# Router scores from normalised rows, the modulation folded into the score weights, and SP's issues reordered

## The chip, the cores and the metric

The kernel runs on one core of a Trainium2 chip. The metric is the time of one execution on the device in microseconds, taken as the median of several runs. The engines are PE (TensorE), DVE (VectorE), ACT (ScalarE), POOL (GpSimd) and SP (SyncE, which here issues nearly all DMAs). Instructions of different engines are ordered by semaphores only.

## The reference

The input is x, 8 batches of 256 rows of 128 numbers. Each batch has a vector c that gives six modulation vectors of 128: mod = silu(c) @ wmod, read as shift and scale for attention (SA, CA), gate (GA), and the same three for the feed-forward part (SB, CB, GB). CA and CB are used as 1 + scale. What matters here:

```
h      = layernorm(x) * (1 + CA) + SA                    # per batch vectors
scores = relu(h @ modr_w1 + modr_b1) @ modr_w2 + modr_b2 # one number per row
top128 = the 128 rows of each batch with the highest scores, kept in row order
w      = softmax(their scores)
tok    = h[top128];  n1 = layernorm(tok); mixing block on n1; tok += attn
n2     = layernorm(tok); top 2 of 8 experts, each 128 -> 512 -> 128 with gelu; tok += moe
h'     = h with the chosen rows replaced by tok * w
x1     = x + gate(GA) * h'
out    = x1 + gate(GB) * fp4_ffn(layernorm(x1) * (1 + CB) + SB)   # 128 -> 352 -> 128
```

## The kernel before

Every engine runs a list of steps, written out by hand as PE_ORDER, DVE_ORDER, ACT_ORDER and POOL_ORDER. `down.0.2-3` is the step `down` with the numbers 0 and 2, then 0 and 3. An engine does its list strictly in that order, and inside a step it waits for the semaphores that the step needs. A wait therefore holds all that is behind it in the same list. The batches form three groups: group 0 is batches 0 and 1, group 1 is 2 and 3, group 2 is 4 to 7.

**First stage, per group.** x rows land in `hx`. DVE takes mean and variance (`lnA.g.0` statistics of the tiles, `lnA.g.1` their joining, `lnA.g.2` the epsilon), POOL takes the inverse root (`rsh`). `lnB` (L935) computes (x - mean) * (1 + CA) and `lnC` (L943) the product with the inverse root plus SA, four tiles of 128x128 in a step. PE transposes (`hT`), multiplies with modr_w1 (`hr`), with modr_w2 (`srow`), and turns the score rows into columns (`scol`); ACT copies each of them from PSUM to SBUF. `mod` is the product for all six vectors, and `modh` is the product for the batches 0 and 1, repeated over the partitions, which ACT copies to `mod_r` (L672, L673). `wT`, `wbc` and `wM` prepare a small folded weight of the mixing block.

**The sort.** DVE (`eq`, L955) and ACT (`sign`, L709) compare each score with all of its batch, `rank` makes the mask (L964), PE's `place` counts, `pl` and `pos` give each row its place: chosen rows to places 0 to 127, the others to 128 to 255. For half 0 of group 0, PE permutes the rows directly (`perm`, copied by ACT at L719). All other rows go by DRAM: POOL's `scatter` (L593) writes a row of 257 numbers (h, its index, x) to `rows_dram`, and SP loads the sorted rows (`load_sorted`, L520) to `sorted_s`, as `hp` and `xp`.

**Second stage, per group.** `n1A`, `n1B`, `n1c`, `n1`: layer norm and transpose. `inproj`, `tanh`, `u`, `yA`, `yB`, `mix`, `attn`: the mixing block. `n2A` to `n2`: second norm; L883 is the shift that `n1B` and `n2B` compute. `logits`, `lgA`, `expl`, `lgB`, `gateT`, `bias2`: the expert gates. `smA`, `expc`, `smB`, `soft`, `smD`: the softmax of the scores.

**Experts.** For each chunk of batches, PE does `up` (to one of two PSUM banks), ACT does `gelu`, PE does `down` into the one PSUM bank `down_ps`, two steps for an expert where a chunk has two batches. DVE (`acc`, L1162) or ACT and POOL (`wg`, `ag`) add the weighted result to the rows, and only then may the next expert's `down` write the bank. Five further PSUM banks (`aux_ps`) are used in turn by all other PE steps.

**Last stage, per unit** (two halves of each group): `fin.u.0` (L1183, L1188) multiplies with the gate, `fin.u.1` (L1194) adds x, then norm and modulation, FP4 quantisation of rows and weights (`fmx` to `fqb`, `wmx` to `wqb`), `gu`, `gact`, `hg`, `hh`, again quantisation, `dn`, `yo`, and an indirect store per half batch.

**Spares.** `spare.n.k` is n matmuls of 128x512 bf16 that nobody reads. They fill waits of PE.

**The queue of SP.** It issues the loads of x and small weights, then the first half of the modulation (store to `mod_dram`, wait, and a load that repeats it over the partitions into `mod_r`), the 16 expert weight loads, the sorted rows of groups 0 and 1, then the second half of the modulation (store at L527, load at L529, 2 MB) and the sorted rows of group 2. The second half is made ready by POOL's `mod.0.1` (L600 to L611).

## Time and profile before

| what | value |
|---|---|
| runs | 229.69, 228.89, 232.57 us; median 229.69 |
| the profiled execution | 229.84 us, of which the span of the profile is 228.1 us |
| PE busy | 208.1 us, 91% of the span |
| DVE busy | 171.8 us, 75% |
| ACT busy | 138.8 us, 61% |
| POOL busy | 91.1 us, 40% |
| mean granted clock of PE | 0.983 |

The span runs from the first to the last instruction of the profile; what lies around it is the rest of the execution's time. A busy share is an average over stages with different limits. PE's busy time contains the spare matmuls. L1307 and L1310 are the helpers through which every matmul and every transpose goes, so these are told apart by the tiles that they write and read. L868, L873, L877 are the three parts of every layer norm's moments, L883 the shift. In the rows below, a time in brackets is how long the engine stood idle just before, and what ended that.

### The profile page before, as it was taken

The numbers are of one execution on the slowest core, as the hardware profiler recorded it, in microseconds if no ns is written. First come the engines' busy times: TensorE is split into PE (matmuls) and PEld (weight loads), VectorE is DVE, ScalarE is ACT, GpSimd is POOL, SyncE is SP. The second block draws the span as 40 slices with busy tenths as digits, with TensorE's granted clock in tenths as the row PEclk, the third lists the DMA queues.
The fourth block names the chain that finished last, engine by engine and source line by source line (L and its number), as shares of the span: only waits on it lengthen the run. The fifth ranks groups of instructions, "written<-read, shape, count | busy, mean of one in ns | idle before, by whom it ended". The sixth has DMA issues, their size and how long they took to land.

```text
span 228.1 us, 4464 instructions
## 1 busy us (share of the span) xinstructions
PE 208.1 (91%) x1375; PEld 170.8 (75%) x1379; DVE 171.8 (75%) x596; ACT 138.8 (61%) x374; POOL 91.1 (40%) x116
## 2 busy tenths in 40 slices
PE   2898999996999899999999999999999999899671
PEld 1254475766999788788798889898998998798451
DVE  3759997859694866888969938886259999966981
ACT  2262575795586847765797446729466579756420
POOL 7278564100568431304110351400330444885763
PEclk9999999997999999999999999999999999999996
DMA  5699835560014600000000000000000000100011
GB/s 160 191 319 357 317 128 152 181 240 0 0 48 141 178 9 0 1 0 3 1 3 0 0 0 3 0 0 3 3 0 0 3 23 3 36 12 27 23 35 35
DMA packets 11686, 15.03 MB, mean 66 GB/s; under 512 B 1440, under 2 KB 7560, under 8 KB 11664
## 3 DMA queue, kind: packets, MB, share of 16 engines
q1 hardware_dynamic: 10384, 11.60, 16.1%
q0 software_dynamic: 1280, 3.16, 3.9%
q8 instruction: 11, 0.18, 0.3%
q14 instruction: 11, 0.09, 0.1%
HBM read 11.58 MB, written 3.18 MB: 65 GB/s over the span
## 4 chain that ended last, share of the span: by engine, by line
PE 64%; DVE 12%; DMA 8%; issue 5%; POOL 4%; ACT 3%; SPq 1%; POOLq 1%; DVEq 0%; ACTq 0%
PE down_ps L1307 23%; PE up_ps L1307 23%; PE aux_ps L1307 15%; PE aux_ps L1310 4%; DMA mod_r<-mod_dram 4%; DMA hx<-x_dram 2%; POOL out_dram L650 2%; DMA rows_dram<-hx,row_to 1%; DVE qa L1260 1%; ACT h1T L799 1%; POOL rstd L578 1%; DVE hx L935 1%; DVE stats L868 1%; ACT hh L709 1%; DMA mod_dram<-h1T 1%
## 5 line engine op out<-in xcount | busy, mean ns | idle before, releaser
L799 ACT ACTIVATE h1T<-up_ps,par 128x256 f32<-128x256 f32 (+1 forms) x160 | 57.5, 431 | 32.5 <-PE up_ps L1307 26.3
L1307 PE MATMUL down_ps<-w_s,h1T 128*128 128x128 f32 x512 | 65.8, 279 | 2.1 <-DVE acc L1162 1.2
L1307 PEld LDWEIGHTS down_ps<-w_s,h1T 128*128 128x128 f32 x512 | 63.5, 196 | 5.4 <-issue 3.9
L1307 PE MATMUL up_ps<-n2T,w_s 128*128 128x256 f32 (+1 forms) x320 | 64.2, 341 | 0.4 <-ACT h1T L799 0.3
L1307 PEld LDWEIGHTS up_ps<-n2T,w_s 128*128 128x128 f32 x320 | 49.5, 191 | 6.5 <-issue 2.5
L578 POOL TENSOR_TENSOR rstd<-veps,half_pow 128x2 f32<-128x2 f32 (+3 forms) x17 | 14.5, 854 | 55.4 <-DVE veps L877 55.4
L1260 DVE SCALAR_TENSOR_TENSOR qa<-qb,qa 128x704 f32<-128x704 f32 (+5 forms) x40 | 26.1, 677 | 3.3 <-ACT qb L663 3.2
L1162 DVE SCALAR_TENSOR_TENSOR acc<-down_ps,gate,acc 128x128 f32<-128x128 f32 x40 | 12.8, 344 | 11.7 <-PE down_ps L1307 10.0
L1307 PE MATMUL aux_ps<-w_guT,h2T 128*128 128x352 f32 x64 | 20.9, 459 | 0.0
L1307 PE MATMUL up_ps<-upper,ones_b 128*128 128x512 bf16 x70 | 18.7, 380 | 0.4 <-issue 0.3
L629 POOL TENSOR_TENSOR acc<-acc,weigh 128x256 f32<-128x256 f32 x12 | 9.6, 802 | 23.4 <-ACT weigh L748 23.4
L593 POOL DMA_INDIRECT rows_dram<-hx,row_to x16 | 16.3, 1021 | 6.3 <-issue 3.9
L467 POOL TENSOR_TENSOR hq<-qa,q_sc 128x704 f32<-128x704 f32 x7 | 10.0, 1426 | 17.9 <-DVE qa L1260 17.9
L1307 PEld LDWEIGHTS aux_ps<-w_dnT,wmod_s 128*128 128x128 f32 (+1 forms) x96 | 11.6, 191 | 4.7 <-issue 4.2
L1307 PE MATMUL aux_ps<-w_dnT,wmod_s 128*128 128x128 f32 (+1 forms) x96 | 12.5, 277 | 2.6 <-ACT wmod_s L846 2.5
L1307 PEld LDWEIGHTS aux_ps<-w_guT,h2T 128*128 128x128 f32 x64 | 11.5, 191 | 4.4
L663 ACT ACTIVATE qb<-qa 128x704 f32<-128x704 f32 (+5 forms) x20 | 11.3, 572 | 4.7 <-DVE qa L1247 4.6
L1307 PEld LDWEIGHTS up_ps<-upper,ones_b 128*128 128x128 bf16 x74 | 6.7, 99 | 8.2 <-issue 3.2
L467 POOL TENSOR_TENSOR h2q<-qa,q_sc 128x256 f32<-128x256 f32 (+1 forms) x6 | 5.1, 842 | 18.2 <-DVE qa L1260 18.2
L748 ACT ACTIVATE weigh<-down_ps,gate 128x128 f32<-128x128 f32 x24 | 7.5, 363 | 6.5 <-PE down_ps L1307 6.3
L650 POOL DMA_INDIRECT out_dram<-yT,row_ix x8 | 9.1, 1135 | 2.3 <-issue 1.2
L1281 DVE SCALAR_TENSOR_TENSOR hh<-gth,aux_ps 128x352 f32<-128x352 f32 x12 | 6.2, 515 | 3.9 <-ACT gth L836 3.9
(198 smaller groups left out, 338.7 us busy)
## 6 DMA issues: line engine op xcount, KB each, us to landing
w_s<-moe_w_dram SPq DMA_DIRECT2D x16, 256.0 KB, 5.8
mod_r<-mod_dram SPq DMA_DIRECT2D x1, 2048.0 KB, 8.7
sorted_s<-rows_dram SPq DMA_DIRECT2D x14, 128.5 KB, 2.2
mod_r<-mod_dram SPq DMA_DIRECT2D x1, 768.0 KB, 4.6
hx<-x_dram SPq DMA_DIRECT2D x2, 256.0 KB, 3.5
hx<-x_dram SPq DMA_DIRECT2D x1, 512.0 KB, 5.6
wmod_s<-wmod_dram SPq DMA_DIRECT2D x1, 256.0 KB, 3.8
w_in_s<-w_in_dram SPq DMA_DIRECT2D x1, 256.0 KB, 5.3
```

Source lines behind the costliest of these rows:

```text
L467: return eng.tensor_tensor(dst.rearrange("p (n k) -> p n k", k=BLK), qa[:, k % 2, 0:n * BLK].rearrange("p (n k) -> p n k", k=BLK), q_sc[:, ...
L578: nc.gpsimd.tensor_tensor(rstd[:, n, 0:w], veps[:, n, 0:w], half_pow[:, 0:w], ALU.pow).then_inc(rstd_ready, 1)
L593: nc.gpsimd.indirect_dma_start(out=rows_dram[:, :], out_offset=bass.IndirectOffsetOnAxis(ap=row_to[:, c:c + 1], axis=0), in_=hx[:, c, :], ...
L629: nc.gpsimd.tensor_tensor(acc[:, first:first + tiles, :], acc[:, first:first + tiles, :], weigh[:, j % 2, 0:tiles, :], ALU.add).then_inc(s ...
L650: nc.gpsimd.indirect_dma_start(out=out[:, :], out_offset=bass.IndirectOffsetOnAxis(ap=row_ix[:, c:c + 1], axis=0), in_=yo(q)[:, j, :], in_ ...
L663: A.activation(qb[:, k % 2, 0:n], qa[:, k % 2, 0:n], ACT.Abs, scale=2.0 ** 22).then_inc(qb_ready, 1)
L748: last = A.activation(weigh[:, j % 2, t, :], down_ps[:, t, :], ACT.Copy, scale=gate[:, first + t, i:i + 1])
L799: last = A.activation(h1T[:, m % 2, hc, 0:n], up_ps[j % UP_BANKS][:, h * n:(h + 1) * n], ACT.Gelu, bias=col("moe_b1", e * HC + hc))
L1162: last = V.scalar_tensor_tensor(acc[:, b, :], down_ps[:, t, :], gate[:, b, i:i + 1], acc[:, b, :], ALU.mult, ALU.add)
L1260: last = V.scalar_tensor_tensor(t, big, 1.5 * 2.0 ** 22, t, ALU.max, ALU.subtract)
L1307: return nc.tensor.matmul(o, lhsT=l, rhs=r, start=start, stop=stop)
L1310: return nc.tensor.transpose(o, src, ident[0:rows, 0:rows])
```

## The change

The scores are computed from the plainly normalised rows. `lnC` is gone and `lnB` becomes one instruction for a tile, (x - mean) * rstd. The scale goes into the weights: `modT` (PE) and `mT` (DVE) give SA and 1 + CA with the features on partitions, `w1c` multiplies modr_w1 with 1 + CA for each batch, and `w1b` gives the bias modr_b1 + modr_w1' SA, one column for each group, which ACT's `hr` copy now adds. The rows that are permuted and scattered are unmodulated. Behind the sort, DVE applies the modulation: `hm.g.0-1` multiplies with 1 + CA and adds SA on half 0, `hu.g.0-1` on half 1, each a tensor_tensor over all batches of the group. `modh` is gone, so the first half of the modulation is loaded for all 8 batches instead of 6 (1 MB instead of 768 KB). ACT no longer copies `perm`; `hm.0.0` reads it from PSUM. SP issues the second half of the modulation ahead of all sorted rows. A new first instruction on DVE fills a tile `warm` that the spares read instead of two constants. All four orders are written anew.

```diff
 PE_ORDER
-modh.0.1 modh.0.0 mod.0.0-1 spare.3.0 hT.0.0 wT.0.0 spare.3.1 hr.0.0 spare.4.2 srow.0.0 wM.0.0 spare.1.3 scol.0.0
-spare.14.4 place.0.0 spare.5.5 hT.1.0 spare.2.6 perm.0.0 hr.1.0 spare.4.7 srow.1.0 spare.4.8 scol.1.0 spare.2.9 n1.0.0
...
-spare.1.14 hr.2.0 spare.12.15 n2.0.0 srow.2.0 logits.0.0 up.0.0 spare.2.16 scol.2.0 up.0.1-2 down.0.0-1 n1.1.0 up.0.3
-gateT.0.0 inproj.1.0-1 inproj.1.3 inproj.1.2 bias2.0.0 up.0.4-5 mix.1.0 down.0.2-3 attn.1.0 soft.0.0 place.2.0
+spare.7.0 mod.0.0 spare.3.1 modT.0.0 spare.5.2 hT.0.0 w1b.0.0 hr.0.0 wT.0.0 spare.3.3 srow.0.0 mod.0.1 spare.1.4
+scol.0.0 spare.10.5 wM.0.0 place.0.0 spare.4.6 hT.1.0 perm.0.0 hr.1.0 spare.4.7 srow.1.0 spare.9.8 scol.1.0 n1.0.0
...
+hr.2.0 spare.15.13 n2.0.0 srow.2.0 spare.2.14 logits.0.0 spare.1.15 up.0.0 scol.2.0 spare.1.16 up.0.1-3 down.0.0-1
+n1.1.0 gateT.0.0 up.0.4 inproj.1.0-1 inproj.1.3 inproj.1.2 bias2.0.0 up.0.5 mix.1.0 soft.0.0 down.0.2-3 attn.1.0
+up.0.6-7 place.2.0 down.0.4-5 up.0.8-9 down.0.6-7 up.0.10-11 n2.1.0 down.0.8-9 up.0.12-13 logits.1.0 down.0.10-11
...
 DVE_ORDER
-silu.0.0 lnA.0.0-2 lnA.1.0 mod.0.0 lnB.0.0 lnC.0.0 lnA.2.0-2 lnA.1.1 wbc.0.0 lnA.1.2 scol.0.0 eq.0.0 lnB.1.0
-rank.0.0-1 lnC.1.0 pl.0.0 pos.0.0 pl.0.1 wM.0.0 lnB.2.0 pos.0.1-2 n1A.0.0-1 pos.0.3 n1A.0.2 lnC.2.0 n1B.0.0 lnB.2.1
...
-n2B.0.0 smA.0.0-1 wmx.0.0 wsc.0.0 wrc.0.0 wq.0.0 smB.0.1-2 lgA.0.0-2 lgB.0.0-3 smB.0.3-5 n1A.1.0-2 lgB.0.4 wmx.0.1
-scol.2.0 n1B.1.0 lgB.0.5-7 eq.2.0-1 rank.1.2 wsc.0.1 fin.0.0 yA.1.0 bias2.0.0 fin.0.1 finA.0.0 acc.0.0 yA.1.1 yB.1.0-1
+silu.0.0 lnA.0.0-2 mod.0.0 lnA.1.0 lnB.0.0 mT.0.0 w1c.0.0 lnA.2.0 wbc.0.0 w1b.0.0 lnA.1.1-2 lnA.2.1-2 scol.0.0 eq.0.0
+lnB.1.0 rank.0.0-1 pl.0.0 pos.0.0 pl.0.1 pos.0.1 rank.0.2 lnB.2.0 pos.0.2 hm.0.0-1 wM.0.0 n1A.0.0-2 pos.0.3 n1B.0.0
...
+n2B.0.0 hu.0.0 wmx.0.0 smB.0.0 lgA.0.0-2 lgB.0.0-5 hm.1.0-1 n1A.1.0 lgB.0.6 n1A.1.1-2 hu.1.0 lgB.0.7 scol.2.0
+smB.0.1-2 n1B.1.0 hu.0.1 fin.0.0-1 hu.1.1 smA.2.0-1 wsc.0.0 finA.0.0 smB.0.3 wmx.0.1 yA.1.0 smB.0.4 yA.1.1 smB.0.5
+bias2.0.0 yB.1.0 smA.1.1 wsc.0.1 acc.0.0 mix.1.0 finA.0.1-2 yB.1.1 eq.2.0-1 mix.1.1 rank.2.0 attn.1.0 n2A.1.0 rank.2.1
...
+wsc.0.2 lgB.1.4-5 smB.1.1 lgB.1.6 smB.1.2 lgB.1.7 acc.0.6 smB.1.3 fra.0.0 smB.1.4-5 hm.2.0-1 n1A.2.0-2 fin.2.0 wrc.0.2
+ix.0.0 smD.1.0 rank.2.2 fqb.0.0 n1B.2.0 hu.2.0 fin.2.1 hu.2.1 fin.1.0 bias2.1.0 finA.2.0 acc.1.0 finA.2.1 smD.1.1
...
 ACT_ORDER
-silu.0.0 modh.0.1 modh.0.0 hT.0.0 wT.0.0 hr.0.0 mod.0.1 srow.0.0 sign.0.0 hT.1.0 perm.0.0 hr.1.0 srow.1.0 n1c.0.0
...
+silu.0.0 hT.0.0 hr.0.0 wT.0.0 srow.0.0 mod.0.1 sign.0.0 hT.1.0 hr.1.0 srow.1.0 n1c.0.0 n1.0.0 sign.1.0 tanh.0.0-1
...
 POOL_ORDER
-rsh.0.0 rsh.2.0 rsh.1.0 mod.0.1 rs1.0.0 scatter.0.0-3 scatter.1.0-2 rs2.0.0 scatter.1.3 rs1.1.0 rs2.1.0 ag.0.1 rsf.0.0
+rsh.0.0 rsh.2.0 rsh.1.0 mod.0.1 rs1.0.0 scatter.0.0-3 scatter.1.0-2 rs2.0.0 scatter.1.3 rs1.1.0 ag.0.1 rsf.0.0
+scatter.2.0 rs2.1.0 scatter.2.1-3 ag.0.3 wqs.0.0 scatter.2.4-7 wqs.0.1 ag.0.5 rs1.2.0 ag.0.7 fqs.0.0 rsf.2.0 rsf.1.0
...
@@ -492,12 +498,11 @@
             sp.dma_start(w_xp_s[:], w_xp[:, :, :]).then_inc(ld_attn, 16)
             sp.dma_start(w_out_s[:], w_out[:, :, :]).then_inc(ld_attn, 16)
 
-            b1 = GROUPS[0][1]
             wait_aux_taken(sp, "mod", 0, 0, 0)
             sp.dma_start(mod_dram[:, 0:GA * D], mod_s[:, 0:GA * D]).then_inc(mod_stored[0], 16)
             sp.wait_ge(mod_stored[0], 16)
-            sp.dma_start(mod_r[:, b1:, 0:GA, :].rearrange("p b m d -> p b (m d)"),
-                         mod_dram[b1:, 0:GA * D].unsqueeze(0).broadcast_to([P, B - b1, GA * D])
+            sp.dma_start(mod_r[:, :, 0:GA, :].rearrange("p b m d -> p b (m d)"),
+                         mod_dram[:, 0:GA * D].unsqueeze(0).broadcast_to([P, B, GA * D])
                          ).then_inc(mod_rows[0], 16)
             for e in range(E):
                 sp.dma_start(w1_s[:, e, :], moe_w1[:, e, :]).then_inc(ld_w1[e], 16)
@@ -516,20 +521,19 @@
                 for b in range(GROUPS[g][0], sum(GROUPS[g])):
                     sp.wait_ge(scattered[b], 16 * HALVES)
                     for half in range(HALVES):
-                        first = XW if g == 0 and half == 0 else 0
+                        first = D if g == 0 and half == 0 else 0
                         sp.dma_start(sorted_s[:, b, half, first:ROW],
                                      rows_dram[b * S + half * P:b * S + (half + 1) * P, first:ROW]
                                      ).then_inc(ld_sorted[b], 16)
 
-            load_sorted(0)
-            load_sorted(1)
             sp.wait_ge(mod_ready, 1)
             sp.dma_start(mod_dram[:, GA * D:], mod_s[:, GA * D:]).then_inc(mod_stored[1], 16)
             sp.wait_ge(mod_stored[1], 16)
             sp.dma_start(mod_r[:, :, GA:, :].rearrange("p b m d -> p b (m d)"),
                          mod_dram[:, GA * D:].unsqueeze(0).broadcast_to([P, B, (NMOD - GA) * D])
                          ).then_inc(mod_rows[1], 16)
-            load_sorted(2)
+            for g in range(NG):
+                load_sorted(g)
             sp.wait_ge(stored, 16 * CHS)
 
 
@@ -666,12 +670,6 @@
                 if kind == "silu":
                     act.wait_ge(ld_par, 16)
                     A.activation(c_tanh[:], col("cT", 0, B), ACT.Tanh, scale=0.5).then_inc(c_tanh_ready, 1)
-                elif kind == "modh":
-                    act.wait_ge(consts, 1)
-                    wait_aux_full(act, kind, a, i, 0)
-                    A.activation(mod_r[:, i, SA, :], aux(kind, a, i, 0)[:, 0:D], ACT.Copy)
-                    A.activation(mod_r[:, i, CA, :], aux(kind, a, i, 0)[:, D:2 * D], ACT.Identity,
-                                 bias=ones[:, 0:1]).then_inc(aux_taken(kind, a, i, 0), 1)
                 elif kind == "mod":
                     wait_aux_full(act, kind, a, i, 0)
                     A.activation(mod_s[:, GA * D:], aux(kind, a, i, 0)[0:B, :], ACT.Copy
@@ -694,8 +692,8 @@
                     wait_aux_full(act, kind, a, i, 0)
                     for g in groups_before(a):
                         wait_aux_full(act, "srow", g, 0, GROUPS[g][1] - 1)
-                    A.activation(hrT[0:n, :], aux(kind, a, i, 0)[0:n, 0:S], ACT.Relu,
-                                 bias=col("modr_b1", rows=n)).then_inc(aux_taken(kind, a, i, 0), 1)
+                    wait_aux_taken(act, "w1b", 0, 0, 0)
+                    A.activation(hrT[0:n, :], aux(kind, a, i, 0)[0:n, 0:S], ACT.Relu, bias=hr_b[0:n, a:a + 1]).then_inc(aux_taken(kind, a, i, 0), 1)
                 elif kind == "srow":
                     b0, nb = GROUPS[a]
                     for n in range(nb):
@@ -923,26 +917,54 @@
+                elif kind == "mT":
+                    wait_aux_full(dve, "modT", 0, 0, 0)
+                    src = aux("modT", 0, 0, 0)
+                    V.tensor_copy(modT[:, SA, :], src[:, 0:B])
+                    V.tensor_scalar(modT[:, CA, :], src[:, B:2 * B], 1.0, None, ALU.add
+                                    ).then_inc(aux_taken("modT", 0, 0, 0), 1)
+                elif kind == "w1c":
+                    wait_aux_taken(dve, "modT", 0, 0, 0)
+                    dve.wait_ge(ld_par, 16)
+                    V.tensor_tensor(w1_ca, col("modr_w1", 0, HR).unsqueeze(1).broadcast_to([P, B, HR]),
+                                    modT[:, CA, :].unsqueeze(2).broadcast_to([P, B, HR]), ALU.mult
+                                    ).then_inc(w1_ready, 1)
+                elif kind == "w1b":
+                    src, low = aux(kind, 0, 0, 0), HR * GROUPS[0][1]
+                    wait_aux_full(dve, kind, 0, 0, 0)
+                    V.tensor_scalar(hr_b[0:low, :], src[0:low, 0:NG], col("modr_b1", rows=low), None, ALU.add)
+                    V.tensor_scalar(hr_b[low:P, NG - 1:NG], src[low:P, NG - 1:NG],
+                                    par[low:P, COLS["modr_b1"][0]:COLS["modr_b1"][0] + 1], None, ALU.add
+                                    ).then_inc(aux_taken(kind, 0, 0, 0), 1)
                 elif kind == "lnB":
-                    if a == 0:
-                        for b in range(nb):
-                            wait_aux_taken(dve, "modh", 0, b, 0)
-                    else:
-                        dve.wait_ge(mod_rows[0], 16)
-                    for t in range(4 * i, 4 * i + 4):
-                        last = V.scalar_tensor_tensor(hx[:, c0 + t, 0:D], raw[:, c0 + t, :], mv[:, n, t, 0:1],
-                                                      mod_r[:, b0 + t // HALVES, CA, :], ALU.subtract, ALU.mult)
-                    mark(last, kind, a, i)
-                elif kind == "lnC":
-                    n = LN[("h", a)]
-                    after("lnB", a, i)
-                        last = V.scalar_tensor_tensor(hx[:, c0 + t, 0:D], hx[:, c0 + t, 0:D], rstd[:, n, t:t + 1],
-                                                      mod_r[:, b0 + t // HALVES, SA, :], ALU.mult, ALU.add)
+                        last = V.tensor_scalar(hx[:, c0 + t, 0:D], raw[:, c0 + t, :], mv[:, n, t, 0:1],
+                                               rstd[:, n, t:t + 1], ALU.subtract, ALU.mult)
+                elif kind in ("hm", "hu"):
+
+                    half = 0 if kind == "hm" else 1
+                    rows = hp[:, bs, half, 0:D]
+                    if i == 0:
+                        dve.wait_ge(mod_rows[0], 16)
+                        if a == 0 and half == 0:
+                            wait_aux_full(dve, "perm", 0, 0, 0)
+                            src = aux("perm", 0, 0, 0)[:, 0:nb * D].rearrange("p (b d) -> p b d", d=D)
+                            V.tensor_tensor(rows, src, mod_r[:, bs, CA, :], ALU.mult
+                                            ).then_inc(aux_taken("perm", 0, 0, 0), 1)
+                        else:
+                            for b in range(b0, b0 + nb):
+                                dve.wait_ge(ld_sorted[b], 16 * HALVES)
+                            mark(V.tensor_tensor(rows, rows, mod_r[:, bs, CA, :], ALU.mult), kind, a, 0)
+                    else:
+                        if a == 0 and half == 0:
+                            wait_aux_taken(dve, "perm", 0, 0, 0)
+                        else:
+                            after(kind, a, 0)
+                        mark(V.tensor_tensor(rows, rows, mod_r[:, bs, SA, :], ALU.add), kind, a, 1)
                 elif kind == "scol":
@@ -1183,8 +1201,7 @@
-                            for b in range(first, first + tiles):
-                                dve.wait_ge(ld_sorted[b], 16 * HALVES)
+                            after("hu", g, 1)
                     elif i == 1:
@@ -1316,22 +1333,32 @@
-                    pe.wait_ge(consts, 1)
+                    pe.wait_ge(warm_ready, 1)
-                        mm(up_ps[1][:], ones_b[:], upper[:].rearrange("p h s -> p (h s)"))
+                        mm(up_ps[1][:], warm[:, 0:P], warm[:])
-                if kind not in ("up", "down", "modh", "mod", "wT", "wM", "wqT", "h2T", "gu", "hqT", "dn"):
+                if kind not in ("up", "down", "modT", "w1b", "mod", "wT", "wM", "wqT", "h2T", "gu", "hqT", "dn"):
-                if kind in ("modh", "mod"):
+                if kind == "modT":
-                    if kind == "modh":
-                        full(mm(o[:, 0:GA * D], silu_c[:, i:i + 1].broadcast_to([P, P]), wmod_s[:, 0:GA * D]), *key_)
-                    elif i == 0:
+                    mm(o[:, 0:B], wmod_s[:, SA * D:(SA + 1) * D], silu_c[:])
+                    full(mm(o[:, B:2 * B], wmod_s[:, CA * D:(CA + 1) * D], silu_c[:]), *key_)
+                elif kind == "w1b":
+                    wait_aux_taken(pe, "modT", 0, 0, 0)
+                    for g, (first, many) in enumerate(GROUPS):
+                        for j in range(many):
+                            last = mm(o[HR * j:HR * (j + 1), g:g + 1], col("modr_w1", 0, HR),
+                                      modT[:, SA, first + j:first + j + 1])
+                    full(last, *key_)
+                elif kind == "mod":
+                    pe.wait_ge(ld_wmod_a, 16)
+                    pe.wait_ge(silu_c_ready, 1)
+                    if i == 0:
...
                 elif kind == "hr":
+                    pe.wait_ge(w1_ready, 1)
-                        last = mm(o[HR * j:HR * (j + 1), 0:S], col("modr_w1", 0, HR), hT[:, j * S:(j + 1) * S])
+                        last = mm(o[HR * j:HR * (j + 1), 0:S], w1_ca[:, b0 + j, :], hT[:, j * S:(j + 1) * S])
```

## Rows read from the trace of the kernel before

**Rows 1.** Chain of waits: start us, length us, what ran or was waited for.

```profile
36.44 3.25 DMA rows_dram<-hx,row_to
...
42.37 8.65 DMA mod_r<-mod_dram
...
53.65 3.44 PE down_ps L1307 x16
...
60.33 1.78 PE down_ps L1307 x16
```

**Rows 2.** Stretches: busy us per engine, PEclk (granted clock), DMA share, GB/s.

```profile
51.00:53.60 2.60, 0.70 (x5) 0.52 (x4) 2.52 (x9) 2.60 (x12) 0.00 (x0) 0.92 0.00 0
53.60:56.60 3.00, 2.95 (x14) 2.98 (x15) 2.93 (x12) 1.02 (x3) 0.00 (x0) 0.50 0.00 0
53.50:108.50 55.00, 53.80 (x356) 47.64 (x357) 41.17 (x158) 35.27 (x84) 20.91 (x25) 0.97 0.13 39
```

**Rows 3.** Timeline, 30 to 59 us: start, us, engine, line, out<-in xcount [idle <-releaser].

```profile
30.27 10.22 SPq L520 DMA_DIRECT2D sorted_s<-rows_dram  x8
...
51.05 0.42 DVE L1188 TENSOR_TENSOR ffa<-sorted_s,mod_r 128x256 f32<-128x256 f32 x1 [2.83 <-DMA mod_r<-mod_dram]
...
52.91 0.59 DVE L1162 SCALAR_TENSOR_TENSOR acc<-down_ps,gate,acc 128x128 f32<-128x128 f32 x2
...
58.36 1.97 PE L1307 MATMUL up_ps<-n2T,w_s 128*128 128x256 f32 x8
```

**Rows 4.** Timeline, first 27 us: the way to the first sort.

```profile
6.87 0.87 DVE L868 BATCH_NORM_STATS2 stats<-hx 128x6 f32<-128x128 f32 x4 [1.27 <-DMA hx<-x_dram]
...
8.05 1.12 DVE L935 SCALAR_TENSOR_TENSOR hx<-hx,mv,mod_r 128x128 f32<-128x128 f32 x4
...
12.52 0.47 ACT L697 ACTIVATE hrT<-aux_ps,par 64x256 f32<-64x256 f32 x1 [0.32 <-PE aux_ps L1307]
...
15.80 0.16 DVE L948 COPY small<-aux_ps 128x4 f32<-128x4 f32 x1 [2.42 <-PE aux_ps L1310]
...
19.39 0.15 DVE L964 SCALAR_TENSOR_TENSOR mask_b<-rank_a,small 128x4 bf16<-128x4 f32 x1
...
21.94 0.44 POOL L611 TENSOR_TENSOR h1T<-h1T 8x128 f32<-8x128 f32 x1
...
23.68 0.49 DVE L868 BATCH_NORM_STATS2 stats<-sorted_s 128x6 f32<-128x128 f32 x2
...
27.15 0.41 PE L1310 MATMUL aux_ps<-ident,xh 128*128 128x128 f32 x2
```

**Rows 5.** Groups by shape, DVE, first 62 us: busy us, mean ns.

```profile
L955 DVE SCALAR_TENSOR_TENSOR hq<-srow,small,upper 128x256 bf16<-128x256 f32 x16 | 6.8, 483 | 0.2
L935 DVE SCALAR_TENSOR_TENSOR hx<-hx,mv,mod_r 128x128 f32<-128x128 f32 x16 | 5.3, 389 | 0.0
L943 DVE SCALAR_TENSOR_TENSOR hx<-hx,rstd,mod_r 128x128 f32<-128x128 f32 x16 | 4.6, 351 | 0.0
...
L1247 DVE SCALAR_TENSOR_TENSOR qa<-w_gu_s,q_ri 128x384 f32<-128x384 f32 x2 | 1.1, 560 | 0.1
...
L979 DVE TENSOR_SCALAR xh<-ramp,key 128x128 f32<-128x128 f32 x4 | 1.0, 311 | 0.0
...
L999 DVE TENSOR_REDUCE small<-srow 128x2 f32<-128x512 f32 x1 | 0.7, 678 | 0.0
```

**Rows 6.** Timeline, 34 to 41 us: the first group's way to its experts.

```profile
34.73 2.54 PE L1307 MATMUL up_ps<-upper,ones_b 128*128 128x512 bf16 x11 [0.16 <-issue]
...
36.27 0.16 DVE L883 SCALAR_TENSOR_TENSOR shift<-mv,rstd 128x2 f32<-128x2 f32 x1 [0.84 <-POOL rstd L578]
...
37.49 0.41 PE L1310 MATMUL aux_ps<-ident,xh 128*128 128x128 f32 x2 [0.23 <-ACT xh L730]
...
40.07 0.23 ACT L779 ACTIVATE le<-lg 128x16 f32<-128x16 f32 x1
```

**Rows 7.** DMA issues begun in 25.6:26.5, us to landing.

```profile
rows_dram<-hx,row_to POOLq DMA_INDIRECT x1, 4.0
```

117 lines of the change are left out of this document (55 added, 62 removed).

## The prediction

> **What bounds the kernel now.** I read the engines' shares in the table above first, then the chain of waits, then stretches, then the timeline around the one place where TensorE stands still. TensorE has work nearly all the time from about 38 us until its last expert at 206.5, and in the first 38 us it is filled with spare matmuls, so there the clock is set by a relay of small steps across DVE, ACT and PE. The chain of waits shows the seam between the two [rows 1]: scatter of rows landing, then the broadcast of the second half of the modulation (mod_r, 8.65 us, landed at 51.0), then the second expert's `down`. SP issues that broadcast behind the loads of the sorted rows of groups 0 and 1 (issued from 30.27 to 40.49 [rows 3]). DVE's `fin.0.0` needs the broadcast and waits 2.83 us for it, and `yA.1.0`, `bias2.0.0` and `acc.0.0` are queued behind it; `acc.0.0` frees the PSUM bank of `down.0.2`. So between 51.0 and 53.6 PE has 0.70 us of work in 2.60, and then runs 3 us at a granted clock of 0.50, which is 1.2 instead of 2.4 GHz [rows 2]: two `down` steps take 3.44 us where two take 1.78 later [rows 1]. The seam thus costs 1.9 us idle, 1.66 us in `down`, and about 0.15, an estimate from the half clock, in `attn.1.0` behind it: 3.7 us.
>
> **The change, part by part.** Times are those of the profiled execution (span 228.1, time 229.84, 0.15 over the median of the runs); a name with two numbers is a step of the orders.
>
> *First score group.* Removed: two matmuls and four ACT copies of `modh`, and `lnC`. Today `lnB.0.0` starts at 8.05 behind `lnA.1.0` (6.87 to 7.7) and the `mod.0.0` copy, and its two passes over four tiles (1.12 and about as much again; 389 and 351 ns an instruction) end near 10.3 [rows 4, 5]. Now `mod.0.0` is copied before the x rows of group 1 land at 6.87, and `lnB.0.0` is four TENSOR_SCALAR; the row nearest in form is L979, four in 1.01 us [rows 5]. So h is ready at 8.7, 1.6 us earlier. But the `hr.0.0` copy on ACT now waits for the new bias (`w1b.0.0`), which on DVE stands behind `mT` (0.3), `w1c` (0.5, a 256-wide two-input operation of 0.42 [rows 3] and a wait), `lnA.2.0` (eight statistics, twice the 0.83 of row 6.87) and `wbc` (0.3): 8.7 + 0.3 + 0.5 + 1.65 + 0.3 + 0.3 = 11.75 against 12.52 [rows 4]. Only 0.8 is left. The PE work of `w1b` (eight one-column products) lies beside this. Ahead of `scol.0.0` PE loses `wM` (moved behind) and ACT the `mod.0.1` copy (behind `srow`): `scol` at 14.4 against 15.80, gain 1.4. The seven spares ahead of everything run before the weights of the modulation land, on an idle PE; without that cover they would cost 7 x 0.23.
>
> *Sort of group 0.* `rank.0.0` at 19.39 waited behind the four STT of `lnB.1.0`; with four TENSOR_SCALAR it starts at 17.5, and `pl.0.0` has no `lnC.1.0` ahead: gain 2.6 at `perm`. Then the fold gives some back: what ACT copied in one operation is now `hm.0.0-1` on DVE, 0.42 + 0.46 in series, with `lnB.2.0` ahead. `n1A.0.0` comes at 21.9 against 23.68 [rows 4], gain 1.8. PE has nine spares instead of four ahead of `scol.1.0`; a spare is 2.54/11 = 0.23 us [rows 6], so `n1.0.0` starts at 25.85 against 27.15: gain 1.3, about kept through group 1's sort. `n2B.0.0` is at 34.9 against 36.27; fifteen spares instead of twelve leave `n2.0.0` at 36.5 against 37.49 and the exponential at 39.35 against 40.07 [rows 6]. Of the prologue's gain 0.7 to 1.4 reaches the experts.
>
> *The seam.* SP moved: the store and broadcast of the second half now stand ahead of all sorted loads. They wait for POOL's last step, 21.94 + 0.44 = 22.4 [rows 4], and those steps start behind two of POOL's roots, which do not move; the store lands 1.8 us later, the broadcast is issued at 24.3, SP is free at 24.7. The first sorted load is due at 28.5, so nothing waits there. The weights still in flight end near 27, then the broadcast takes at most its 8.65 [rows 1]: landed by 33 to 36. `fin.0.0` is reached at 44.8, so it is covered by 9 us and the wait of 2.83 goes. What is late next is DVE's own work. From `n2B.0.0` to `acc.0.0` DVE took 52.91 - 36.27 = 16.64 us [rows 3, 6]. Less 2.83; less what left this stretch: eq.2.0-1 (eight of L955, 0.41 start to start, 3.3), smA.0 (0.85), wrc and wq.0 (0.3 + 0.5), rank.1.2 (0.1): 5.05. Plus what came: smB.0.0 (0.9), six `hm`/`hu` operations of 256 (0.37 apart, 0.46 where one waits for the other: 2.4), smA.2.0-1 for four batches (twice the 0.68 of L999, 1.4), yA.1.1, yB.1.0, smA.1.1 (0.9): 5.6. That is 14.35, and 1.1 more because the work that used to fill the wait for the logits is gone: `acc.0.0` starts at 34.9 + 15.45 = 50.35 and ends at 50.95. PE, meanwhile, does `up.0.0` to `up.0.5`, `down.0.0-1`, four `inproj`, `bias2.0.0`, `mix.1.0` and now also `soft.0.0` ahead of `down.0.2`, and reaches it at 51.0. The two meet, so PE has no gap and I take the full clock: `down.0.2-3` 1.78, `attn.1.0` 0.9, `up.0.6` at 53.7. Before it was 58.36 [rows 3], of which 0.16 is `place.2.0`, now behind. Gain there: 4.5.
>
> *DMA queues beside it.* The broadcast now runs beside the scatters of group 0. One that began beside the weight loads took 4.0 us to land [rows 7], one on quieter engines 3.25 [rows 1]; bounds: nothing, or 0.75 later for each. The sorted loads stand behind the broadcast, so `hu.0.0` could get its rows at 35 to 36.5; DVE has 2 us to spare there before the logits. I take nothing. In a sentence of its own: the Trainium skill, "DMA: Bandwidth & Descriptors" (Queues, rings and completion order), says that each DMA engine takes turns between the queues that have work, packet by packet; by it the scatters share with 2 MB of broadcast, and the rows of group 0 would come with the end of the broadcast and the sum would lie between 225.9 and 227.5. The step from 3.25 to 4.0 agrees in direction.
>
> *Behind the seam.* DVE owes more than PE: from `acc.0.0` to `n2B.2.0` it gets eq.2 (3.3), wrc and wq.0 (0.8), `hm.2`/`hu.2` (four of 512 columns, 0.65: 2.6), one `hg`/`hh` pair and small steps (1.8), less 2.7 moved ahead: 5.8 us more. It was busy 41.17 of the 55.0 us from 53.5 to 108.5 [rows 2], so 13.8 were idle. In sum over the kernel DVE gains 16 x (0.28 + 0.04) and pays 5.6 in `hm`/`hu`: nothing. Group 2's eight loads come a little earlier, as `row_to.2` does. ACT makes one visit to the exponential's table less in the middle, where it was not what PE waited for. Bounds of what comes back here: -0.5 (a short PE wait for group 2's norm goes too) and 2.1 (DVE is only 2.4 ahead at `attn.1.0`, PE 4.5). I take 0.6, near the lower, since 13.8 idle stand against 5.8. The tail behind the last expert keeps its order, with three spares fewer.
>
> **Sum.** 1.0 (prologue) + 1.9 + 1.66 + 0.15 (seam) - 0.2 (the two ends don't meet exactly) = 4.5, less 0.6: 3.9. 229.84 - 3.9 = 225.9 us.
>
> **The rivals.**
> A. *Nothing comes back, and the small PE waits later go as well*: 4.6 to 6.5 gained, 225.2 to 223.3. For it: PE did 53.80 us of 55 behind the seam, so it is the bound there, and 5.8 fits in 13.8. Chance 0.34.
> B. *The forecast*: 3.0 to 4.6 gained. Chance 0.38.
> C. *DVE becomes the wait at the seam*: if `acc.0.0` ends 1.5 us after PE is there, by small waits in its 40 steps or by late sorted rows at `hu.0.0`, that is 1.5 of idle, and with the low clock again 1.8 more: 4.5 - 1.5 - 1.8 - 0.6 = 0.6 gained, 229.2; without the low clock 227.4. For it: the meeting is within 0.1 us on 15 counted. Chance 0.18. Of it 0.05 is that the scatters take turns with the broadcast: rows of group 0 at 36.5 to 38.2 for a `hu.0.0` that can wait to 36.6, so 0 to 1.6 late, 225.9 to 227.5, or 229.2 with the low clock.
> D. *Slower: group 2's second norm comes too late for PE.* Place: `n2.2.0`, which PE reaches near 106.6. Its `n2B.2.0` is 1.9 us of ACT ahead. It was at 108.5, where the last stretch of rows 2 ends; less DVE's lead of 2.4, plus 5.8 if none of it falls into idle time: 111.9, PE ready 114, idle 7.4 and the low clock 1.7: 229.84 - 4.5 + 9.1 = 234.4. It ends slower than before from a PE wait of 4.5 us on. Against it: the idle 13.8 us. Chance 0.08, 0.05 of it beyond 2%.
> E. *The change doesn't do what it says*: the broadcast still lands after `fin.0.0`, because POOL's steps or the weights run late. Only the prologue's 1.0 stays: 228.8. It would need 9 us of delay. Chance 0.02.
>
> **How the numbers follow.** About 2% (4.6 us) is what a measurement of this kernel can tell from no change. Faster by more is A, 0.34; slower by more is the far part of D, 0.05; the rest, 0.61, lies within. The range reaches from A's end with 0.3 added for costs that lie below their bounds (223.0) to C's end with 0.6 added (229.8), which leaves out D's 0.08 and, as my counts of small steps may be off in either direction, about 0.1 more. The likeliest case alone is 225.2 to 226.9.
>
> **What would show it.** `hr.0.0` on ACT near 11.75, not 10.7; `rank.0.0` near 17.5; `n2.0.0` near 36.5; broadcast landed before 36 and no wait of DVE for it; `acc.0.0` near 50.4; granted clock 1.00 from 51 to 57; `up.0.6` near 53.7; DVE busier than 0.75 from 54 to 105. Wrong if PE stands over 1 us ahead of `down.0.2`, or ahead of `n2.2.0`, or if `spare.15.13` ends well after `n2c.0.0`.

## The result

The forecast was 225.9 us with a range of 223.0 to 229.8. Measured: 231.4 us median (230.16 to 232.64, 20 runs) against 230.39 us (228.83 to 234.07, 20 runs) for the kernel before on the same chips; the ratio is 1.0058, 95% interval 1.0034 to 1.0081. The change makes the kernel 0.6% slower, some 1.3 us. The forecast is wrong in sign and outside its range. The times in us that are given for a run are medians of all its executions, while the ratios leave out those over 1.5% slower than the fastest of the same kernel (one of ten in r2, five of ten in r6, two of six in r18, in each of the three the profiled one among them), so that r6 and r18 have ratios lower than their medians suggest.

The profiled execution of after took 232.42 us, of which 230.7 are span. One thing has to be set straight before the two traces are compared: the x rows of group 1 landed at 7.58 and not at 6.87 [rows 4], and the step `n2.0.0` near 37 us keeps a nearly fixed distance to them (29.8 us in after, r2, r3 and r5). The same loads landed between 6.87 and 8.54 in the twenty executions profiled for this study (7.23 to 8.15 in three others of old kernels), so this is scatter and not the change. "Against the x rows" below means: less this landing.

The timeline of after, sync engine first (start us, us, engine, line, out<-in, [idle <-releaser]):

```profile
23.44 0.29 SPq L530 DMA_DIRECT2D mod_dram<-h1T  x1
29.97 0.38 SPq L532 DMA_DIRECT2D mod_r<-mod_dram  x1
30.60 11.96 SPq L525 DMA_DIRECT2D sorted_s<-rows_dram  x8
...
36.13 0.16 DVE L876 SCALAR_TENSOR_TENSOR shift<-mv,rstd 128x2 f32<-128x2 f32 x1 [0.84 <-POOL rstd L582]
41.91 0.42 DVE L961 TENSOR_TENSOR sorted_s<-sorted_s,mod_r 128x256 f32<-128x256 f32 x1 [5.63 <-DMA sorted_s<-rows_dram]
...
43.50 0.17 DVE L1122 TENSOR_TENSOR lg<-aux_ps,par 128x16 f32<-128x16 f32 x1
...
46.62 3.75 PE L1324 MATMUL up_ps<-n2T,w_s 128*128 128x256 f32 x8 [4.47 <-ACT h1T L792]
50.17 3.09 PE L1324 MATMUL down_ps<-w_s,h1T 128*128 128x128 f32 x16
...
58.61 2.03 PE L1324 MATMUL down_ps<-w_s,h1T 128*128 128x128 f32 x16
...
61.37 1.89 PE L1324 MATMUL up_ps<-n2T,w_s 128*128 128x256 f32 x8
```

Read it downward. The 16 KB store leaves SP at 23.44, and SP's next issue comes 6.5 us later, since it waits for that store. Only then does the 2 MB broadcast start, and the sorted loads behind it. DVE reaches `hu.0.0` (L961) at 36.3 and stands 5.63 us for the rows of group 0. The logits (L1122) are queued behind it: they start at 43.50, were due before 39.5, and the gelu (its table is loaded after the gate's exponential on ACT) is late by as much. PE idles 4.47 us at `up.0.2` and then works at half clock: `up.0.2-3` take 3.75 us where two take 1.96 in a run below. `down.0.2` starts at 58.61, not at 53.65 as in [rows 1], nor at the 51.0 forecast; `up.0.6` at 61.37 against 58.36 [rows 3]. Two views of after show what the rows waited for: the chain of waits (start us, length us, what), and the list of DMA issues begun in 28 to 41 us (count, KB each, median us to landing):

```profile
29.90 7.96 DMA rows_dram<-hx,row_to
37.88 0.32 SPq L525
38.24 3.56 DMA sorted_s<-rows_dram
...
46.62 3.75 PE up_ps L1324 x8
```

```profile
mod_r<-mod_dram SPq DMA_DIRECT2D x1, 2048.0 KB, 10.3
sorted_s<-rows_dram SPq DMA_DIRECT2D x4, 128.5 KB, 3.9
sorted_s<-rows_dram SPq DMA_DIRECT2D x2, 64.5 KB, 6.4
rows_dram<-hx,row_to POOLq DMA_INDIRECT x7, 5.8
```

A scatter that started at 29.90, as the broadcast did, took 7.96 us to land; the one of before that stood in the chain took 3.25 [rows 1]. The loads are hit as well, and the medians hide it: the two of group 0 that SP issued right behind the broadcast, at 30.60 and 31.02, took 9.6 and 9.7 us and landed at 40.2 and 40.7, next to the end of the broadcast at 40.3; the other two, issued at 37.88 and 38.24, took 3.3 and 3.6. In the same stretch of before the median scatter took 3.1 us and a sorted load of 128 KB 2.3:

```profile
sorted_s<-rows_dram SPq DMA_DIRECT2D x6, 128.5 KB, 2.3
sorted_s<-rows_dram SPq DMA_DIRECT2D x2, 64.0 KB, 2.5
rows_dram<-hx,row_to POOLq DMA_INDIRECT x7, 3.1
```

The old seam is gone as forecast (no wait for mod_r at `fin.0.0`, full clock from 54 on), and a worse one stands in its place 7 us earlier. Stretches of after (us, busy of PE, PEld, DVE, ACT, POOL, PEclk, DMA share, GB/s):

```profile
10.00:16.00 6.00, 5.60 (x35) 1.80 (x34) 3.50 (x29) 2.69 (x7) 2.31 (x2) 0.72 0.70 242
42.00:46.60 4.60, 0.15 (x1) 0.01 (x1) 4.08 (x18) 2.46 (x5) 0.00 (x0) 0.90 0.22 59
46.00:53.00 7.00, 6.38 (x24) 5.70 (x25) 6.63 (x28) 3.54 (x10) 0.85 (x1) 0.53 0.01 2
```

4.45 us without work and 7 us at half clock, against 1.9 idle and 3 us in [rows 2]. The first row is a second new place of low clock, in the prologue.

### The profile page after: what moved, and what is told of

Its sections match the earlier page's. It is cut to its first block, busy times and chain, and to the rows that moved or that the text cites. A ratio compares the mean times of both kernels' runs of the same rounds, so it can differ in the third digit from the quotient of the medians.

```text
span 230.7 us, 4507 instructions
## 1 busy us (share of the span) xinstructions
PE 211.9 (92%) x1400; PEld 172.1 (75%) x1400; DVE 174.2 (76%) x598; ACT 134.8 (58%) x367; POOL 92.1 (40%) x116
## 4 chain that ended last, share of the span: by engine, by line
PE 56%; DVE 13%; DMA 10%; POOL 9%; issue 6%; ACT 3%; SPq 1%; POOLq 1%; DVEq 0%; ACTq 0%
PE down_ps L1324 19%; PE up_ps L1324 18%; PE aux_ps L1324 15%; DMA rows_dram<-hx,row_to 5%; POOL rows_dram L597 5%; PE aux_ps L1327 3%; DMA sorted_s<-rows_dram 3%; DMA hx<-x_dram 2%; DVE hq L977 2%; POOL rstd L582 2%; DVE hx L944 1%; ACT h1T L792 1%; DVE stats L861 1%; ACT L792 1%; POOL out_dram L654 1%
## 5 line engine op out<-in xcount | busy, mean ns | idle before, releaser
L1324 PE MATMUL up_ps<-n2T,w_s 128*128 128x256 f32 (+1 forms) x320 | 66.0, 346 | 4.6 <-ACT h1T L792 4.5
L1324 PEld LDWEIGHTS up_ps<-n2T,w_s 128*128 128x128 f32 x320 | 51.0, 194 | 11.7 <-issue 6.6
L582 POOL TENSOR_TENSOR rstd<-veps,half_pow 128x2 f32<-128x2 f32 (+3 forms) x17 | 15.1, 893 | 35.5 <-DVE veps L870 35.2
L1277 DVE SCALAR_TENSOR_TENSOR qa<-qb,qa 128x704 f32<-128x704 f32 (+5 forms) x40 | 25.5, 652 | 2.5 <-ACT qb L667 2.3
L1324 PE MATMUL up_ps<-warm 128*128 128x512 bf16 x79 | 22.6, 412 | 1.5 <-DVE warm L893 1.5
L1324 PEld LDWEIGHTS up_ps<-warm 128*128 128x128 bf16 x79 | 7.5, 105 | 11.1 <-issue 4.7
L654 POOL DMA_INDIRECT out_dram<-yT,row_ix x8 | 10.3, 1287 | 2.4 <-issue 1.2
L473 POOL TENSOR_TENSOR h2q<-qa,q_sc 128x256 f32<-128x256 f32 (+1 forms) x6 | 4.5, 753 | 13.0 <-DVE qa L1277 13.0
L837 ACT ACTIVATE wmod_s<-aux_ps 128x256 f32<-128x256 f32 x16 | 6.2, 390 | 4.8 <-PE aux_ps L1327 3.8
## 6 DMA issues: line engine op xcount, KB each, us to landing
mod_r<-mod_dram SPq DMA_DIRECT2D x1, 2048.0 KB, 10.3
```

The source lines that it names most:

```text
L473: return eng.tensor_tensor(dst.rearrange("p (n k) -> p n k", k=BLK), qa[:, k % 2, 0:n * BLK].rearrange("p (n k) -> p n k", k=BLK), q_sc[:, ...
L582: nc.gpsimd.tensor_tensor(rstd[:, n, 0:w], veps[:, n, 0:w], half_pow[:, 0:w], ALU.pow).then_inc(rstd_ready, 1)
L654: nc.gpsimd.indirect_dma_start(out=out[:, :], out_offset=bass.IndirectOffsetOnAxis(ap=row_ix[:, c:c + 1], axis=0), in_=yo(q)[:, j, :], in_ ...
L1277: last = V.scalar_tensor_tensor(t, big, 1.5 * 2.0 ** 22, t, ALU.max, ALU.subtract)
L1324: return nc.tensor.matmul(o, lhsT=l, rhs=r, start=start, stop=stop)
```

## The experiments

Theory L: late scattered rows, and what queues behind the DVE instruction that waits for them. Rivals: W, DVE's added work on the rows; P, the prologue's low clock; later C, the 2 MB of broadcast in the way of the scatters and the sorted loads, against S, the slow store alone. Ratios are to the kernel before, run beside each.

**One half of the change at a time.** r3 is after with SP's old order; r4 is before with SP's new one.

```
r3, on after:                          r4, on before:
+load_sorted(0)                        -load_sorted(0)
+load_sorted(1)                        -load_sorted(1)
 <store and broadcast of second half>   <store and broadcast of second half>
-for g in range(NG):                   -load_sorted(2)
-    load_sorted(g)                    +for g in range(NG):
+load_sorted(2)                        +    load_sorted(g)
```

> The changed kernel with the sync engine's old order (sorted rows of groups 0 and 1 ahead of the second half of the modulation). Theory L: hu.0.0 no longer waits past 38, the logits come by 39.5, but the broadcast is issued at 42 or later and fin.0.0 stands to 50 or later, as in the kernel before; the time is that of the kernel before within 1 us (229.4 to 231.4). If the reorder alone is what lost the time, it comes to 228.5 or less. Rival W: VectorE's extra work stays and so does the loss: 231 to 232.

> The kernel before with only the sync engine's new order. Here no instruction on VectorE ahead of the logits needs scattered rows. Theory L: the broadcast goes from the end of the seam and nothing takes its place ahead of the logits; down.0.2 comes 1 to 3 us earlier than 53.65, and the time falls by 1 to 2.5 us to 227.9 to 229.4. If the late broadcast was never worth anything (its wait was covered, or the scatters beside it pay it back at n1A.1.0), it stays within 0.5 us of 230.4; if the store waits for the weights, the broadcast is issued near 30 here as well.

r3: 230.37 us, ratio 0.9993 (0.9957 to 1.0028). r4: 227.85 us, ratio 0.9916 (0.9879 to 0.9952). So the reorder alone gains 0.8% in the old kernel, and in the changed kernel it turns 0.9993 into 1.0058, a loss. In r4 the broadcast is as late as in after (issued 28.69, 10.1 us) and the scatters as slow (5.8), but nothing on DVE ahead of the logits reads sorted rows, and no stretch from 25 us on falls below full clock. The harm comes from the two halves meeting at `hu.0.0`. W expected 231 to 232 for r3 and is out as the whole story. In r3 `fin.0.0` stood 5.62 us for the broadcast, to 51.24: the old seam is back there, and longer.

**Who is queued behind the wait.** r2 moves one step on DVE, r5 all that read sorted rows ahead of the gate's end.

```
 after: n2B.0.0 hu.0.0 wmx.0.0 ... lgB.0.0-5 hm.1.0-1 n1A.1.0 lgB.0.6 n1A.1.1-2 hu.1.0 lgB.0.7
 r2:    n2B.0.0 wmx.0.0 ... (as after) ... n1B.1.0 hu.0.0-1 fin.0.0-1
 r5:    n2B.0.0 wmx.0.0 ... lgB.0.0-7 hm.1.0-1 n1A.1.0-2 ... n1B.1.0 hu.0.0-1 fin.0.0-1 hu.1.0-1
```

> The changed kernel with hu.0.0 moved on VectorE from behind n2B.0.0 to just ahead of hu.0.1, behind the gate's chain. The rows and the broadcast land as late as before. Theory L says that the damage is what stands behind the waiting instruction: the logits start by 39.3 and not 43.5, up.0.2 by 43 and not 46.6, the low clock at 46 to 52 shrinks, and the time falls by 1.5 to 3 us to 228.4 to 229.9. Rival W: the same instructions run, only later, so under 0.5 us of change. A third way, that the wait moves to hm.1.0, whose rows land at 41.8 too: the gate's last two steps stand behind it and acc.0.0 is no earlier, and the gain is 1 us or less.

> The changed kernel with hu.0.0, hm.1.0 to n1A.1.2 and hu.1.0 all moved on VectorE behind the last step of the gate. The run with hu.0.0 alone moved showed the wait again at hm.1.0 (3.2 us, to 44.98), with the gate's last step and n1.1.0 behind it. Theory L, in its first form (only what queues behind a waiting instruction counts): the gate is done by 43, and the time falls 1 us or more below that run, to 227 or less. Theory F (the rows of group 1 themselves are the floor: n1.1.0 stands in TensorE's own order ahead of up.0.3, and it cannot start until they have landed near 43): TensorE idles 2.5 to 3.2 us ahead of n1.1.0 as before, and the time is within 0.7 us of the 228.1 of that run.

r2: 228.1 us, 0.9929 (0.9888 to 0.9970): 1.3% gained by one step moved; the logits start at 39.11 and `up.0.2` at 42.25. But the wait came back at `hm.1.0`, 3.24 us, to 44.98, with the gate's last step and `n1.1.0` behind it (PE idle 3.13 us there). r5: 228.0 us, 0.9894 (0.9865 to 0.9924). L's first form asked for 227 or less and missed; F asked for PE idle of 2.5 to 3.2 us ahead of `n1.1.0` and missed that (1.19); its time came within 0.7 us of r2 by the medians, while by the ratios r5 is 0.35% (0.8 us) ahead, inside the noise. The gate is done by 42.9, DVE then waits 1.02 us for the rows of group 1, and `n1.1.0` comes at 47.91. Moving the consumers takes away what queues behind the wait; what is left is the rows themselves.

**Why the rows are late.** r1 sends the store from ACT's queue; r6 issues the weights of experts 5 to 7 behind the sorted rows of groups 0 and 1; r15 cuts the broadcast.

```
r1: ACT: hr.1.0 srow.1.0 [wait mod_ready; dma_start(mod_dram second half)] n1c.0.0
r6: SP:  experts 0..4 | store | broadcast | load_sorted(0), (1) | experts 5..7 | load_sorted(2)
r15: SP: experts 0..7 | store | broadcast of GA only, 0.5 MB | load_sorted(0), (1)
         | broadcast of SB, CB, GB, 1.5 MB | load_sorted(2);  fin.*.2 waits for the second part
```

> The changed kernel, with one issue moved: the 16 KB store of the modulation's second half leaves from ScalarE's queue (behind srow.1.0) and no longer from the sync engine's, where 6.5 us lay between it and the broadcast. Theory L (late rows: the small store waits behind the experts' weights in the sync engine's queue, so the broadcast and the scattered rows of group 0 come late, VectorE stands at hu.0.0 to 41.9 with the logits behind it): the store lands within 3 us of its issue, the broadcast is issued at 26 to 28 in place of 29.97, hu.0.0 starts at or before 39.5 and the time falls by 2 to 4 us to 227.4 to 229.4. If the 16 KB waits on the 16 engines and not in the queue, the store takes 5 us or more again and nothing changes. Rival W (VectorE's added work on the rows is the cost): hu.0.0 may come earlier, but the time moves by under 0.5 us. Rival P (the prologue lost its gain through the low clock at 11.8 to 15, and that is the cost): under 0.5 us too.

> The changed kernel with one change on the sync engine: the weights of experts 5 to 7 (some 1.5 MB of the 4 MB) are issued behind the sorted rows of groups 0 and 1, and no longer ahead of the second half's store. Theory Q (the 16 KB store and the first half's broadcast aside, everything from 23.4 on is late since the 16 engines still have weights to move until 27): the store issued near 23.5 lands within 3 us, the broadcast is issued at 26.5 or before and has landed by 36.5, the scatters of group 1 find the engines freer, hu.0.0 starts at 38 or before and hm.1.0 at 41.5 or before; the time falls by 3 to 4.5 us to 226.9 to 228.4. If the store is slow by itself (a write behind which a read of DRAM waits, whatever lies ahead), it takes 5 us or more again and the gain is under 1.5 us. Rival W (VectorE's work): under 0.5 us of change.

> The changed kernel with the second half's broadcast in two: the 0.5 MB that fin.0.0 needs stays ahead of the sorted rows, the 1.5 MB that only fin.0.2 and later steps read goes behind the rows of groups 0 and 1. VectorE's order, the weights and the store stay. Theory C (contention: 1 MB of scattered and loaded rows lands late since the broadcast's 2 MB share the engines with it): the scatters take 3 to 4 us as in the kernel before and not 5.5, hu.0.0 starts at 38 or before in place of 41.9, hm.1.0 at 42.5 or before, no wait of PE over 2 us at up.0.2, and the time falls by 3 us or more, to 228.4 or less. Theory S (only the 6.5 us of the store count: they hold back the sorted loads that stand behind it on the sync engine): the store is as late as before, the first load is issued near 30.5 again, and hu.0.0 stays at 40 or later.

r1: 231.75 us, 1.0061 (1.0026 to 1.0097), no change. ACT could issue the store only at 26.22, SP sent the broadcast at 29.85, the same time as ever, and `hu.0.0` started at 42.52. The run doesn't separate the queue from the engines as well as it should have, since the issue itself moved by 2.8 us and the scatters of group 0 started 1.5 us later than in after (27.21 against 25.72), behind a longer low clock in the prologue; another issuing engine brought the end no earlier. The Trainium skill says as much, in "DMA: Bandwidth & Descriptors" (Issuing engines are not separate DMA queues): transfers of every issuing engine run on the same 16 DMA engines and mix with each other; these times agree.

r6: 227.87 us, 0.9820 (0.9770 to 0.9870). The median lies inside its 226.9 to 228.4; the ratio, times the 230.74 us of the kernel before beside it, gives 226.6. The store went from 6.5 us to 2.9 (23.39 to the next issue at 26.32), `hu.0.0` started at 39.16 and `hm.1.0` at 43.46; the forecasts of 38 and 41.5 missed by 1.2 and 2.0. So Q's mechanism holds in the trace and was sized too large: the 2 MB broadcast, from 26.32 to 36.5, still lay beside the scatters of group 0 (7.0, 6.5 and 6.2 us).

r15: 226.68 us, 0.9807 (0.9755 to 0.9860). Its timeline:

```profile
23.03 0.29 SPq L530 DMA_DIRECT2D mod_dram<-h1T  x1
31.15 0.38 SPq L532 DMA_DIRECT2D mod_r<-mod_dram  x1
31.57 8.27 SPq L525 DMA_DIRECT2D sorted_s<-rows_dram  x8
39.88 0.43 SPq L537 DMA_DIRECT2D mod_r<-mod_dram  x1
...
37.36 0.43 DVE L965 TENSOR_TENSOR sorted_s<-sorted_s,mod_r 128x256 f32<-128x256 f32 x1 [1.97 <-DMA sorted_s<-rows_dram]
38.95 0.17 DVE L1126 TENSOR_TENSOR lg<-aux_ps,par 128x16 f32<-128x16 f32 x1
...
42.07 1.96 PE L1329 MATMUL up_ps<-n2T,w_s 128*128 128x256 f32 x8 [0.81 <-ACT h1T L796]
...
51.48 2.03 PE L1329 MATMUL down_ps<-w_s,h1T 128*128 128x128 f32 x16
```

Here the store is even slower (8.1 us) and the sorted loads are issued 1 us later than in after, and yet the rows of group 0 are there 4.55 us earlier. That is C over S: what differs in the code is 1.5 MB that no longer goes ahead of the loads. The scatters take 4.0 us in the median of 28 to 41 us in place of 5.8, and the loads issued behind the broadcast 4.0 to 4.5 in place of 9.6 and 9.7. Some 0.9 us of the 4.55 are not the edit's: this execution kept the full clock in its prologue, and its last scatter of group 0 started at 29.00 against 29.90. r10, below, is the cleaner partner. `down.0.2` starts 7.1 us earlier than in after, and 2.2 earlier than in before.

**The prologue's low clock.** r10 puts 14 spare matmuls in place of 5 ahead of `hT.0.0`.

> The changed kernel with 14 spare matmuls in place of 5 ahead of hT.0.0, nothing else. Theory P (the prologue's low clock, 0.50 from 11.8 to 15, is what cost the change its gain): the clock stays at 1.00, n2.0.0 comes 0.5 to 1 us earlier against the landing of the x rows, and the time falls by as much. Theory L: the clock may stay up and n2.0.0 come 0.7 us earlier, but VectorE waits at hu.0.0 for rows whose time hangs on the broadcast and the store behind the weights, so hu.0.0 starts within 0.4 us of where it did, up.0.2 too, and the time moves by under 0.4 us.

After had PE idle for 1.89 us before `hT.0.0` and then fell to half clock from 11.8 on; r10 had no idle time there:

```profile
5.00:10.00 5.00, 5.00 (x27) 2.45 (x25) 3.36 (x19) 0.00 (x0) 2.02 (x5) 1.00 0.83 253
10.00:16.00 6.00, 5.18 (x42) 2.17 (x42) 4.11 (x33) 3.55 (x10) 2.40 (x2) 1.00 0.70 243
...
36.55 0.38 PE L1327 MATMUL aux_ps<-ident,xh 128*128 128x128 f32 x2
```

`n2.0.0` against the x rows: 30.62 in before, 29.80 in after, 29.07 in r10. And the time: 232.03 us, 1.0067 (1.0032 to 1.0102), no gain at all: DVE waited 7.4 us at `hu.0.0` in place of 5.6. P is right on the clock and wrong on the cost. L's forecast of the time (under 0.4 us of change) stands; that `hu.0.0` and `up.0.2` would start within 0.4 us of where they did does not, as both came 0.95 us later, behind a broadcast issued 0.9 us later.

Set beside r15, r10 also tells which transfer held the rows. Both kept the full clock in the prologue, both had a slow store (7.8 and 8.1 us), and in both the last scatter of group 0 started near 29.0, ahead of the broadcast, and landed in 2.8 us. The chains of waits, first of r10 and then of r15 (start us, length us, what), reach the last load of group 0 at the same time and part there:

```profile
31.31 0.58 SPq L525
...
33.22 9.52 DMA sorted_s<-rows_dram
```

```profile
31.57 0.58 SPq L525
...
33.23 4.00 DMA sorted_s<-rows_dram
```

With 2 MB issued ahead of it (30.89, landed at 42.0) the load took 9.52 us, with 0.5 MB 4.00, and `hu.0.0` started at 42.86 and 37.36. So slow scatters are not needed for the late rows of group 0: the sorted loads behind the broadcast on SP are enough, and they land about when it does. Whether they wait in SP's queue or share the 16 engines with it, no run separates.

**The work itself.** r11 cuts the row multiplications and additions to one column and keeps each instruction and wait.

> The changed kernel with the modulation of the sorted rows cut to one column for every hm and hu but hm.0.0 (the rows stay unmodulated: that part of the computation is left out); each instruction and each of its waits stays. Rival W (the added work on VectorE is the loss): some 20 instructions of 0.43 to 0.8 us fall to 0.1 to 0.2, and the time falls by 1.5 us or more, to 229.9 or less. Theory L (the wait ahead of them is the loss): hu.0.0 still starts near 42, the logits 0.3 us earlier, and the time falls by 0.3 to 1 us.

230.46 us, 0.9986 (0.9948 to 1.0025). `hu.0.0` still waited 6.9 us, to 42.39, and the seam stood as it was, so W does not explain the seam. But L asked for 0.3 to 1 us and the fall is 0.7% of after, some 1.6 us, just over W's 1.5. Against r10, which ran beside it and like it kept the full clock in the prologue, `n1.1.0` comes 1.6 us earlier (0.5 of it because the rows landed earlier) and the last root of the tail 3.2 us. The work has a price of its own that the sum had put near nothing, and it is as large as the whole 1.3 us by which after is slower than before. Two things thus stand side by side: with the broadcast cut in two the changed kernel is 2% faster than before (r15), and without the row work it would not be slower than before (r11). Only the first is large enough for the distance of 5 us to the forecast.

**Adding up.** The edits are those above, put together, and one more on DVE:

```
r7 = r4 + r6's edit      r8 = r6 + r10's      r9 = r5 + r6 + r10
r12 = r9 + expert 0's weights between the first store and the wait for it
r13 = r3, r14 = r12, r16 = r12 + r15's split; each with, on DVE,
      fin.0.0-1 yA.1.0 smB.0.3 yA.1.1 smB.0.4-5 bias2.0.0 acc.0.0 and then hu.1.* smA.2.0-1 wsc.0.0 finA.0.0 wmx.0.1 yB.1.0 ...
r17 = the kernel before with r15's order on SP      r18 = r15 + r6's edit
```

> Three edits on the changed kernel together: hu and hm with n1A.1 behind the gate on VectorE, experts 5 to 7 behind the sorted rows of groups 0 and 1 on the sync engine, 14 spare matmuls ahead of hT.0.0. If the waits add up (rows of group 1 land 2 to 3 us earlier than in r5, the gate does not wait for them, no low clock in the first 16 us), n1.1.0 comes at 45 to 46 in place of 47.9 and the time is 1 to 2.5 us under r6, 1.6 to 2.6 per cent under the kernel before (224 to 226.5). If up.0.2 and down.0.0 already follow the logits with no gap in r5, what is left is work and not waiting, and it comes within 0.5 us of r5 and r6.

> The changed kernel with the sync engine's old order, as r3, and on VectorE acc.0.0 with what it needs (yA.1, smB.0.3 to 5, bias2.0.0) right behind fin.0.0-1; ten other steps (hu.1.1, smA.2, finA.0.0, wmx.0.1, yB.1 and so on) come after it. Theory D (VectorE's new order is why r3 gained nothing: 5.1 us of steps ran between the late fin.0.0 at 51.24 and acc.0.0 at 56.33, where the kernel before had 1.9): acc.0.0 comes 2.5 to 3 us earlier, at 53.4 to 54, down.0.2 at 54 to 54.6 against 57.08, the low clock at 55 to 60 is shorter, and the time falls 1.5 to 3 us below r3, to 1 per cent or so under the kernel before. Rival: down.0.2 was late for the broadcast alone, and PE works off the rest later anyway: within 0.5 us of r3.

> r12 with the same move of acc.0.0 on VectorE. There down.0.2 waited 0.5 to 0.6 us for it and n1.1.0 0.7 us for its rows. Theory D gives what the wait was, 0.5 us, and no more: 226.8 against 227.3. If VectorE's load at 50 to 60 (4.9 of 5 us) is the bound there, what was put off comes back as a wait ahead of down.0.4 or attn.1.0, and nothing is gained.

> The kernel before with the second half's store and its first 0.5 MB of broadcast ahead of the sorted rows, and the other 1.5 MB behind those of groups 0 and 1. With the reorder alone (r4) it waited 0.9 us at n1A.1.0 for rows and 1.0 us of PE hung on that. Theory C: those go, 0.3 to 1 us is gained on r4: a ratio of 0.985 to 0.990 to the kernel before. By the prologue's measured worth (n2.0.0 0.8 us earlier at the low clock, 1.5 us at full clock, against the landing of the x rows) r15, at 0.981, should stay 0.8 to 1.5 us ahead of this run; if this run comes to 0.981 too, the rest of the change is worth nothing in any order.

> r15 with the weights of experts 5 to 7 behind the sorted rows of groups 0 and 1. The store lands in 2 to 3 us and not 8.1, the first broadcast is issued at 26.5 or before and not at 31.15, and the scatters have the engines to themselves from 29 on. VectorE's 2.0 us at hu.0.0 shrink to under 0.5 us and PE's 0.8 us at up.0.2 go: 0.3 to 1 us faster than r15 (225.7 to 226.4 against 226.7, ratio 0.977 to 0.980). If nothing on PE's path hung on them any more, it is within 0.3 us of r15; if the weights issued at 40 to 43 beside the 1.5 MB hold up the rows of group 2 or expert 5, it is slower by 0.5 us or more.

| run | us | ratio (95%) | x rows of group 1 | `down.0.2` | last root less `down.0.2` |
|---|---|---|---|---|---|
| after | 231.4 | 1.0058 (1.0034 to 1.0081) | 7.58 | 58.61 | 153.3 |
| r3 | 230.37 | 0.9993 (0.9957 to 1.0028) | 7.42 | 57.08 | 154.6 |
| r4 (old kernel) | 227.85 | 0.9916 (0.9879 to 0.9952) | 7.37 | 52.56 | 154.2 |
| r5 | 228.0 | 0.9894 (0.9865 to 0.9924) | 8.06 | 54.16 | 152.5 |
| r6 | 227.87 | 0.9820 (0.9770 to 0.9870) | 7.77 | 54.64 | 153.1 |
| r7 (old kernel) | 227.75 | 0.9875 (0.9831 to 0.9919) | 8.15 | 53.37 | 154.2 |
| r8 | 226.95 | 0.9835 (0.9780 to 0.9889) | 7.89 | 53.57 | 153.3 |
| r9 | 227.59 | 0.9878 (0.9834 to 0.9923) | 7.73 | 53.44 | 152.5 |
| r12 | 227.33 | 0.9844 (0.9800 to 0.9888) | 8.54 | 53.44 | 153.7 |
| r13 | 230.13 | 0.9966 (0.9936 to 0.9995) | 7.84 | 53.57 | 157.7 |
| r14 | 229.38 | 0.9936 (0.9896 to 0.9975) | 7.72 | 52.91 | 156.1 |
| r15 | 226.68 | 0.9807 (0.9755 to 0.9860) | 7.40 | 51.48 | 153.5 |
| r16 | 228.63 | 0.9897 (0.9846 to 0.9947) | 7.65 | 51.20 | 155.6 |
| r17 (old kernel) | 227.12 | 0.9866 (0.9835 to 0.9898) | 7.23 | 51.98 | 154.2 |
| r18 | 226.3 | 0.9795 (0.9749 to 0.9842) | 8.42 | 54.16 | 153.7 |

Of the runs told only here: r7 was to gain 0.5 to 1 us on r4 and gained 0.4% (0.9 us) by the ratios and 0.1 us by the medians, which come from different chips; r8 was to lie 0.5 to 1.5 us under r6 and does by the medians (0.9 us) but not by the ratios, so that run is open; r12 was to lie 0.3 to 1 us under r9 and does, within the noise; r16 was to lie 0.3 to 1 us under r14, which it does, and to be the best of all at 226 or less, which it missed for the reason of r14.

The last three columns are of the profiled executions: the landing of the x rows, the start of the step, and the distance from there to the last root of the final norm on POOL (211.86 in after). In these runs of the changed kernel this distance is 152.5 to 154.6 wherever DVE's order around `acc.0.0` is left alone (152.4, 153.3 and 153.1 in r1, r2 and r10). So there most of what one run gains on another is there by the start of `down.0.2`; only r11, with less row work, has a shorter way behind it, 151.4. r9 missed its 224 to 226.5 since `down.0.2` came no earlier than in r8: once the rows no longer block the gate, it stands at 45.7, 45.7 and 44.9 us against the x rows in r8, r9 and r12. VectorE works 4.97 us of the 5 from 50 to 55 in r9 and reaches `acc.0.0` only at 52.69, 5.7 us of other steps after `fin.0.0`.

r13 and r14 tried to take those steps away and are the most instructive misses. In r13 `down.0.2` came 3.5 us earlier than in r3, as theory D asked, at 53.57, and the time fell by 0.3% instead of 1.5 to 3 us. In r14 it came 0.5 earlier than in r12, which against the x rows is 0.3 later, and the time was 2 us longer. The waits of PE in r14 between 50 and 60 us (what waited <- for what: us, times, longest) say where it went:

```profile
PE aux_ps L1331 <- DVE yT L1098: 1.8, 1, 1.8
```

`attn.1.0` needs `yB.1.1`, which had been put behind `acc.0.0`; PE lost 2.1 of 5 us from 55 to 60 there, and 1.1 more at the masks' matmul of group 2 behind it. A step of one chain had been paid for with the next one's.

r17 answers what the rest of the change is worth when SP's order harms neither kernel: 0.9866 for the old kernel against 0.9807 for the changed one, about 0.6% or 1.4 us. The intervals overlap, so this gain is likely and not certain; the two traces agree with it (`down.0.2` less the x rows' landing 44.08 in r15 and 44.75 in r17, and 0.7 us less behind it). r18, at 0.9795, is the fastest run; against r15 the step is inside the noise. In its profiled execution the store did take only 1.5 us, but the broadcast was issued at 26.72, just past the 26.5 that was forecast; DVE waited 0.68 us at `hu.0.0`, not under 0.5, and PE 0.31 at `up.0.2`. r15 and r18 both beat the kernel before by about 2%.

## Why the prediction was wrong

**Prologue, 1.0 us: right within 0.2.** n2.0.0 came 0.8 us earlier against the x rows (29.80 against 30.62). On the way there the checkpoints were worse. Less the 0.71 us by which the x rows landed late, `hr.0.0` on ACT came at 11.64 (11.75 forecast, right), `scol` at 15.67 (14.4), `rank.0.0` at 18.97 (17.5), `n1A.0.0` at 23.05 (21.9), and `n2.0.0` at 36.67 (36.5). The step that failed here is `scol`, whose spares and `mod.0.1` I had timed at full clock, while PE idled 1.89 us ahead of `hT.0.0` and lost half its clock behind that. At full clock `scol` comes as forecast (15.09 less 0.53 in r15) and the gain is 1.5 (r10). The profiled span hides all of it behind an offset of the x rows of 0.7 us.

**The store, 1.8 us: wrong, 6.5.** I took the duration from row 42.37, where the store of before had run at 40.54 on idle engines; r3 shows the same 1.94 (40.39 to 42.33) for the old place. At 23.44 in after the engines were moving weights, at 380 GB/s and more until 28 and half that until 29, where the prediction had them end near 27. The sentence "the broadcast is issued at 24.3" carried everything behind it: sorted loads at 28.5 (measured 30.60), broadcast landed by 36 (40.3). The broadcast itself took 10.3 us for "at most its 8.65". r6 brings the store down to 2.9 us, and `hu.0.0` starts at 39.16 in place of 41.91.

**Beside and behind the broadcast, "I take nothing": this is the term that decided.** I bounded a scatter's delay at 0.75 us from rows 7, which lay beside weights; measured 5.8 us in the median and 7.96 for the last one of group 0 against 3.25, up to 4.7 us. The sorted loads behind the broadcast I named and gave no price: they took 9.6 us against 2.5, and by r10 and r15 they alone are enough to hold the rows of group 0 back. Rows of group 0 came at 41.9 for a `hu.0.0` that, as the prediction said, can wait to 36.6: 5.3 us late where its rival allowed 0 to 1.6 with a chance of 0.05. The rule cited there from the Trainium skill, in "DMA: Bandwidth & Descriptors" (Queues, rings and completion order), is that each engine takes turns between the queues with work; this trace agrees in that the scatters slowed down beside the broadcast. The prediction drew from it that the rows would come with the end of the broadcast, and so they did, at 41.8 for 40.3 here and at 42.7 for 42.0 in r10, in the latter by way of SP's own loads. The sign was there; the size came from a row with another partner and from an end of the broadcast that was 4 to 7 us too early.

**What queues behind it: not counted.** The prediction named the time to which `hu.0.0` can wait, but not that the logits, ACT's exponential, the table load and `up.0.2` all stand behind it; r2 shows that this one place in the order is worth 1.3%.

**The old seam, 3.7 us: most of it in r4** (full clock, `down.0.2` 1.6 us earlier against the x rows and `down.0.4` 3.0; by the ratio 1.9 us, with a new wait of 0.9 us for rows at `n1A.1.0`) and right in after as far as the wait for mod_r is gone. In after a new seam, 4.5 us idle and 7 us of half clock, took its place.

**DVE and PE meet at 51.0: wrong by 7.6 us in after, and by 0.5 in r15** (`acc.0.0` at 50.54 against 50.35 forecast, `down.0.2` at 51.48). With the rows nearly on time the count of DVE's steps was good, and r15's 226.68 us lies 0.8 above the forecast. r15 has another order on SP, so this bears out the count and not the forecast of the kernel as changed, which never got there.

**Behind the seam, 0.6 given back: measured 0.4 gained, inside the bounds of -0.5 to 2.1.** From `up.0.6` to the last root on POOL there are 150.5 us in after (61.37 to 211.86) and 150.9 in before (58.36 to 209.23). Nothing is given back between the two kernels, although r11 shows that the row work costs some 1.6 us in all; D, at `n2.2.0`, did not happen. The kernel did end slower, by a mechanism that I had as a fraction of C and never as the slower case.

## What to carry to other kernels

Price a small store or load by what its queue and its engines hold at the new time, not by the row of a quiet moment; a store that took 1.9 us at rest took 6.5 and 8.1 behind bulk weights. When a bulk transfer is moved off one wait, list every small transfer that now runs beside it or is issued behind it, and who reads it, and cut the bulk so that only the part that is needed first goes first: here 0.5 of 2 MB did. And when a step that reads transferred data is put into an in-order engine's list, what stands behind it counts more than its own 0.4 us.

## What the runs showed of the hardware

- Scatters (indirect DMA from POOL) with 2 MB of broadcast beside them took 5.8 us to land in the median of seven, without it 3.1.
- Loads of 64 and 128 KB that SP issued right behind the 2 MB broadcast took 9.5 to 10.5 us (after, r10) and landed next to its end; behind 0.5 MB they took 4.0 to 4.5 (r15), the sorted loads of before took 2.3 to 2.5 in the median.
- PE idled 1.89 us before `hT.0.0` in after and had a granted clock of 0.72 in 10 to 16 us; in r13, with the same instructions there, it idled 1.88 and kept 1.00. Nearly the same idle time thus went with both levels of the clock; in r15 1.16 us of it went with 1.00, in r18 2.61 us with 0.54 in 12 to 14. What decides between them these runs don't show. With the stretch filled by spare matmuls (r8 to r10, r12) it was 1.00 each time. In after 4.47 us idle were followed by 0.53 in 46 to 53.
- The landing of the same first loads scatters by 1.7 us between executions (6.87 to 8.54), more than the 1.3 us that this change is worth. One profiled execution against one other must be set to a common event first.
